# First batch's value products and second batch's scores issued ahead of the wait for the row transfers, with ScalarE's first copy of heads beside them

### What does this kernel compute?

```python
log_D = where(ltr, fcum_t - fcum_s, -inf) + ig_s           # gates: running sums of log_sigmoid
D = exp(log_D - max_s(log_D))                              # dt in the kernel
C = (q @ k.T / sqrt(16)) * D                               # scores (bank) times dt -> cmat
h = C @ v / (max(abs(C.sum(-1)), exp(-max_log_D)) + 1e-6)  # values -> hts -> natural
x1 = x + (h - mean(h)) * rsqrt(var(h) + 1e-6) * ln_scale   # per head
xq = act_quant(layernorm(x1))                              # 8 bit, per token
inter = silu(xq @ ternary(w_gate).T) * (xq @ ternary(w_up).T)
out = x1 + act_quant(fwht(inter)) @ ternary(w_down).T
```

### What does the change do?

TensorE's list: the four `values(0, j)` and `scores(1)` now stand in front of the wait for the row transfers. Behind it come `exponent(4)`, `natural(0)` and then the exponents 5 to 11, all in one run; the loop over the batches begins at batch 1. ScalarE's list: `evacuate(0)` stands in front of `head_pairs(2, 4)`, and `square(0)` between the first and the second exp of batch 1; neither is done again in the loop. The instructions are the same ones, in another order. VectorE's, GpSimd's and the transfer queues' lists are as they were.

```diff
@@ ScalarE
             nc.scalar.activation(enm[:, :, :].rearrange("p b h -> p (b h)"), bank[7][:, 0:P], ACT.Exp,
                                  scale=-1.0).then_inc(enm_ok, 1)
+            evacuate(0)
             head_pairs(2, 4)
-            for j in range(NJ):
+            exps(1, 0)
+            square(0)
+            for j in range(1, NJ):
                 exps(1, j)
             abs_sum(2)
             for b in range(B):
                 for j in range(NJ):
                     if b + 2 < B:
                         exps(b + 2, j)
-                    if j == NJ - 1:
+                    if j == NJ - 1 and b > 0:
                         evacuate(b)
-                square(b)
+                if b > 0:
+                    square(b)
                 if b < 2:
                     act.wait_ge(qtd_ok, 1)
                     head_pairs(4 + 2 * b, 6 + 2 * b)
@@ TensorE
+            pe.wait_ge(v_in, 16)
+            for j in range(NJ):
+                values(0, j)
+            scores(1)
             pe.wait_ge(ind_in, 16)
             pe.wait_ge(rows_in, 16 * 3 * (HG - 1))
             pe.wait_ge(soft_in, 16 * 3 * 2)
-            for n in range(NJ, 2 * NJ):
+            exponent(NJ)
+            natural(0)
+            for n in range(NJ + 1, 3 * NJ):
                 exponent(n)
-            pe.wait_ge(v_in, 16)
-            for b in range(B):
+            for b in range(1, B):
                 for j in range(NJ):
                     values(b, j)
                     if b + 2 < B:
```

### Where does the old version spend its time?

One profiled execution on the slowest core, in us unless ns is written; L12 is line 12 of the kernel. 1 busy time (PEld: TensorE's weight loads), 2 busy tenths in 40 slices (PEclk: granted clock), 3 DMA queues, 4 the chain that ended last, 5 costly groups with the idle time before them and its releaser, 6 DMA issues.

```text
span 174.7 us, 3324 instructions
## 1 busy us (share of the span) xinstructions
PE 130.7 (75%) x1161; PEld 79.5 (46%) x1161; DVE 129.2 (74%) x357; ACT 104.4 (60%) x153; POOL 71.7 (41%) x95
## 2 busy tenths in 40 slices
PE   7999993979998979773944695682396998667743
PEld 2477472234533525342521273640375775656631
DVE  6782833008499989989936999999979999996321
ACT  7305945687487686776176423753156887756780
POOL 7150340000717548375483672675044373452000
PEclk9999999699999999998585799879579999999995
DMA  5999970000000000000000000000000010000100
GB/s 131 418 411 398 268 81 14 0 0 6 2 0 4 0 0 4 2 4 0 2 0 0 0 0 0 0 6 0 30 0 0 32 33 0 30 32 0 34 30 30
DMA packets 3508, 8.74 MB, mean 50 GB/s; under 512 B 824, under 2 KB 2408, under 8 KB 2852
## 3 DMA queue, kind: packets, MB, share of 16 engines
q1 hardware_dynamic: 2724, 4.99, 8.8%
q10 hardware_dynamic: 576, 3.42, 5.8%
q0 software_dynamic: 192, 0.12, 0.5%
HBM read 6.89 MB, written 1.05 MB: 45 GB/s over the span
## 4 chain that ended last, share of the span: by engine, by line
DVE 37%; PE 24%; issue 12%; POOL 10%; ACT 8%; SPq 4%; DMA 2%; DVEq 0%; POOLq 0%; ACTq 0%
POOL small L521 7%; DVE cmat L296 5%; PE bank L561 5%; SPq L324 4%; PE pair L742 4%; DVE ftiny L997 4%; DVE qt L975 4%; DVE cmat L983 3%; PE bank L577 2%; DMA glhs<-parts 2%; PE pair L643 2%; DVE dt L296 2%; PE pair L764 2%; PE pair L622 2%; PE pair L665 2%
## 5 line engine op out<-in xcount | busy, mean ns | idle before, releaser
L868 DVE TENSOR_TENSOR cmat<-bank,dt 128x512 f32<-128x512 f32 x32 | 20.1, 684 | 16.4 <-PE bank L634 11.6
L722 PE MATMUL bank<-wq,xqt 128*128 128x512 bf16 x64 | 20.8, 447 | 7.8 <-ACT wf L434 4.8
L405 ACT ACTIVATE dt<-pair 128x512 f32<-128x512 f32 x32 | 18.4, 598 | 9.1 <-PE pair L625 5.8
L521 POOL TENSOR_TENSOR small<-small,mhalf 128x16 f32<-128x16 f32 x8 | 23.3, 2916 | 0.7
L296 POOL TENSOR_TENSOR cmat<-cmat 128x256 f32<-128x256 f32 x16 | 15.1, 963 | 20.5 <-DVE cmat L983 20.5
L742 PE MATMUL pair<-second,dt 128*128 128x128 f32 x128 | 18.2, 301 | 2.1 <-ACT dt L440 2.1
L518 POOL TENSOR_SCALAR small<-small 128x16 f32<-128x16 f32 x8 | 1.9, 235 | 40.4 <-DVE small L899 40.4
L742 PEld LDWEIGHTS pair<-second,dt 128*128 128x128 f32 x128 | 16.9, 213 | 2.8 <-ACT dt L447 2.2
L715 PE MATMUL pair<-first,dt 128*128 128x128 f32 x64 | 10.3, 285 | 10.3 <-DVE outb L1019 9.7
L622 PE MATMUL pair<-cmask,identb 128*128 128x512 bf16 x28 | 11.7, 416 | 7.8 <-ACT dt L405 4.7
L296 POOL TENSOR_TENSOR dt<-cmat 128x256 f32<-128x256 f32 x16 | 13.1, 841 | 9.5 <-PE pair L715 9.2
(11 more groups left out here) (126 smaller groups left out, 293.2 us busy)
## 6 DMA issues: line engine op xcount, KB each, us to landing
vaug<-ctx_in_dram SPq DMA_DIRECT2D x1, 1095.5 KB, 10.1
x<-x_in_dram SPq DMA_DIRECT2D x2, 512.0 KB, 5.7
ctxt<-ctxt_in_dram SPq DMA_DIRECT2D x1, 1024.0 KB, 8.3
wf<-wg_in_dram ACTq DMA_DIRECT2D x1, 1024.0 KB, 5.8
wf<-wu_in_dram ACTq DMA_DIRECT2D x1, 1024.0 KB, 9.9
wf<-wd_in_dram ACTq DMA_DIRECT2D x1, 1024.0 KB, 15.6
out_dram<-outb SPq DMA_DIRECT2D x8, 128.0 KB, 1.9
grhs<-indb SPq DMA_DIRECT2D x1, 384.0 KB
```

The source lines that it names most:

```text
L405: nc.scalar.activation(dt_[:, n % (2 * NJ), :], expo_bank[n % 2][:, :], ACT.Exp).then_inc(exp_ok, 1)
L521: nc.gpsimd.tensor_tensor(small[:, u, 6, :], small[:, u, 5, :], mhalf[:, :], ALU.pow).then_inc(hrs_ok, 1)
L722: last = nc.tensor.matmul((gate2, up2)[n][hf][:, :], xqt[:, b, c, :], wq[n][:, I * c + 512 * hf:I * c + 512 * hf + 512], start=(c == 0), s ...
L868: nc.vector.tensor_tensor(cmat[:, j, :], qk_bank[j][:, :], dt_[:, (NJ * b + j) % (2 * NJ), :], ALU.mult).then_inc(c_ok, 1)
```

### What were the times without the change?

| | |
|---|---|
| median of 3 runs | 176.78 us (176.11 to 177.38) |
| the profiled execution's own time, its span | 176.48 us, 174.7 us |
| granted TensorE clock, mean of the span | 0.909 |
| busy: PE, DVE, ACT, POOL | 130.7, 129.2, 104.4, 71.7 us |
| chain that ended last, by engine | DVE 37%, PE 24%, issue 12%, POOL 10%, ACT 8%, SPq 4%, DMA 2% |

### What happened to the run time?

Run time went down by 1.5%.

The changed kernel takes 173.32 us (median of 4 runs, 172.52 to 174.06); beside them the kernel before took 176.44 us (median of 4, 174.49 to 177.38). The ratio is 0.9847, with a 95% interval of 0.98 to 0.9893: 1.5% faster, about 2.7 us. The profiled execution took 172.52 us with a span of 170.7 us and a mean granted clock of 0.926.

What follows compares the result with a forecast made beforehand. ScalarE sets the pace once the rows land; 2.3 us of copy, wait and squaring leave its list ahead of batch 3's exps and return only in part, so about 2.2 us are gained: 174.6 us, range 173.3 to 176.2.

Steps and rivals of the forecast that it cites:

- ScalarE sets the pace there: Once the rows have landed, ScalarE bounds the first stage; before the change it begins batch 3's exps only at 42.65.
- the copy, the wait and the squaring are 2.3 us ahead of batch 3's exps: On ScalarE, these leave the stretch from 39.09 to about 41.4, 2.3 us, and come back only in part.
- the squaring, put between batch 1's exps, delays the weight sum by some 0.3 us: On ScalarE, the moved squaring delays the weight sum behind batch 1's exps by some 0.3 us.
- the qblk fills, which the early copy pushes back, done at 31.3: On ScalarE, the copy pushes the 1.33 us fill from 28.21 to about 30.0, done by 31.3, before the first exponent.
- the shorter run of exponents 8 to 11 gives about 0.3 us back: On TensorE, exponents 8 to 11 without value products between them give back the squaring's delay of some 0.3 us.
- batch 1's exponents start when they did: Behind the row transfers: the rows land no earlier, so these exponents keep their start; the wait ends at 30.74.
- the loop of GpSimd and VectorE passes on what it gets: Behind the weight total, the loop keeps about 7.2 us a batch; its earlier start is what reaches the end.
- later orders move and the second stage meets its low clock at worse moments: Second stage, TensorE: eats the gain and adds 2 us, about 178.8 us; slower by over 1% had chance 0.05.

### Why was the prediction right, and which terms of its sum were not?

The forecast was 174.6 us, 2.2 us faster, because the copy of the first batch's heads, the wait for TensorE to turn them and the squaring leave ScalarE's list ahead of batch 3's exps. The kernel became 2.7 us faster by the ratio (0.9847, interval 0.98 to 0.9893), at 173.32 us on the fast edge of the range of 173.3 to 176.2.

The main cause, outright: with the first batch's work issued in the wait for the rows, the stretch from the first exponent matmul behind the rows to the weight total's mean, which releases VectorE into batch 2, fell from 15.48 to 12.77 us. 1.45 us of that is ScalarE's move, 0.88 us is TensorE's clock, and 0.38 us is the run of exponents without value products between them: the differences between the rows below, each from one profiled execution. The loop behind runs at its old pace. The stretch, read from the engines' timelines, in us:

| kernel | first exponent to first exp | batch 1's exps | weight sum | batch 2's exps | to batch 3's first exp | to the mean | sum |
|---|---|---|---|---|---|---|---|
| before | 1.05 | 2.73 | 1.89 | 2.78 | 3.46 | 3.57 | 15.48 |
| before, TensorE kept busy in the gap by twelve unread matmuls | 0.62 | 2.28 | 1.89 | 2.78 | 3.46 | 3.57 | 14.60 |
| TensorE's new order, ScalarE's old one, TensorE kept busy | 0.64 | 2.28 | 1.89 | 2.38 | 3.45 | 3.58 | 14.22 |
| changed kernel | 0.76 | 3.07 | 1.89 | 2.37 | 1.12 | 3.56 | 12.77 |

Point by point:

- That ScalarE sets the pace there, and that the copy, the wait and the squaring are 2.3 us ahead of batch 3's exps: right. That step fell from 3.46 to 1.12 us, by 2.34.
- That the squaring, put between batch 1's exps, delays the weight sum by some 0.3 us: this term was mis-sized. Those exps take 3.07 us with the turn and the squaring among them, and 2.28 us without them at the same clock: 0.79 us. The squaring and the copy beside it alone hold ScalarE for 0.55 us (31.69 to 32.24), and 0.22 us before them go by without an exp. Another 0.12 us went ahead of the first exp. The forecast had the qblk fills, which the early copy pushes back, done at 31.3, before the first exponent; but the rows that it read put that exponent's start at 30.74. In the changed kernel the fills ran until 31.07 with the first exponent started at 30.22, and the first exp came 0.76 us behind that start instead of 0.62 to 0.64. So ScalarE's move gives 2.33 - 0.79 - 0.12, about 1.4 us, where the forecast's terms make it 2.0 (2.3 less 0.3).
- That the shorter run of exponents 8 to 11 gives about 0.3 us back: right. Batch 2's exps take 2.38 instead of 2.78 us.
- That batch 1's exponents start when they did, with no term for their pace: this missed one. Their matmuls ran in the kernel before at a granted clock of 0.50 after TensorE's 3.10 us of waiting, and the filled gap keeps it at 1.00. With only the gap filled by unread matmuls, the kernel before took 175.23 us against 175.97 us (ratio 0.9938, 0.989 to 0.9986) and the stretch was 0.88 us shorter. The forecast looked for the clock in the second stage alone, as a danger.
- The two errors work against each other (some 0.6 us too much on ScalarE, 0.88 us missing on TensorE). That the sum of 2.2 us lay so near the stretch's 2.71 us is partly luck.
- That the loop of GpSimd and VectorE passes on what it gets: right. GpSimd's power of batch 1 and that of batch 4 both come 3.23 us earlier in the changed kernel's profile, 0.52 us of which is that the first exponent started earlier in that execution.
- That later orders move and the second stage meets its low clock at worse moments, for 2 us more: this did not occur. In the two profiles the kernel before took 93.0 us from 81.70 us to the end, at a mean granted clock of 0.85, and the changed kernel 92.2 us from 78.47 us, which is 3.23 us earlier, at 0.86.
- A danger that the forecast did not name lies in the first stage. With TensorE's new order but ScalarE's old one, seven of ten executions took 177.13 to 178.84 us, and only three of nineteen of the kernel before (median 175.97 us) took as long. In the profiled one of these TensorE waited 1.77 and 1.16 us for ScalarE, its clock then stood at 0.50 from 40 to 44 us, and the stretch took 16.74 us. The other three took 174.44 to 175.69 us (ratio 0.996, 0.9897 to 1.0023). With unread matmuls in those waits the ten times lay from 173.67 to 176.03 us and the stretch took 14.22 us. What brought the clock down in the one profiled execution stays open. In the changed kernel the clock was 1.00 from 30 to 46 us.

VectorE makes batch 1's products 8 us earlier in the changed kernel, and that pays nothing: it then waits 6.7 us for the weight total. With the scores that allow it moved back behind the rows, the stretch was the same 12.77 us and the ratio to the kernel before 0.9821 (0.9743 to 0.9898).

What stays open: the profile of the changed kernel is shorter by 4.0 us in all, 3.2 us to the end of the first stage and 0.7 to 0.8 us more by the first Hadamard maximum of the second stage (106.54 to 102.57 us on VectorE's line). The clock there stands at 0.50 in some stretches in every profile, at slightly different times, and one execution of each does not tell whether the change shortens these stretches; the ratio of the runs fits the 2.7 us of the first stage by itself.

### What carries over to other kernels?

An unfilled wait can cost more than the work that it could have held: here the matmuls behind a wait of 3.10 us ran at half the clock, for 0.88 us. So price the clock of the stretch behind a wait, from its rows, as a term of its own. Work that is moved out of a bound engine's list comes back where it is put: here 0.9 of ScalarE's 2.3 us returned, most of it between batch 1's exps. And moving work forward on one engine alone brings only part of the gain, because that engine then waits for the other: TensorE's new order alone, with its waits filled, shortened the stretch by 1.26 us, and both lists together by 2.71 us.

### What did the runs show of the hardware that was not expected?

TensorE's granted clock did not fall behind every wait. Behind the 3.10 us of waiting in the kernel before it stood at 0.50. Behind a wait of 1.77 us in the changed kernel (ahead of the third exponent of batch 2), and behind one of 1.96 us for the rows when batch 1's scores were moved behind them, it stayed at 1.00. With TensorE's new order alone the same 1.77 us were followed by a second wait of 1.16 us, where the kernel before has one wait of 0.92 us ahead of that exponent, and behind the two the clock was 0.50 for over 4 us. That is one of the long executions of that kernel, and no profile of a short one stands beside it, so it is not shown that the second wait made the difference. With twelve unread matmuls in the two waits the clock stayed at 1.00.
